# Low queries of an attention block subtracted by VectorE out of PSUM instead of by TensorE, and the first maxima of head group 1 moved

**Profile.** How to read it: one execution, slowest core, us unless ns; L and a number is a source line. 1 busy time by engine, 2 the same in 40 slices (tenths; PEclk the granted TensorE clock), 3 DMA queues, 4 the chain that set the end, 5 groups by cost and what they waited for, 6 DMA issues and landing times. The chain is left out here.

```text
span 1021.7 us, 25463 instructions
## 1 busy us (share of the span) xinstructions
PE 967.5 (95%) x7886; PEld 785.7 (77%) x7886; DVE 765.4 (75%) x3211; ACT 673.3 (66%) x1053; POOL 522.5 (51%) x483
## 2 busy tenths in 40 slices
PE   5499999999999999999999977999999999999997
PEld 4478788777778787787778755888888888888886
DVE  4688877787878788787778775677777777777775
ACT  3146456565656566565656555688888888888886
POOL 2138757575766667575757646433333333333330
PEclk9579989999999999999999988899999999999999
DMA  9634545444454635454454510000000000000000
GB/s 274 149 76 117 128 106 129 118 118 120 116 130 107 143 105 137 113 122 119 118 121 118 136 44 21 1 11 11 11 10 21 10 10 10 10 10 10 11 11 21
DMA packets 55152, 80.57 MB, mean 79 GB/s; under 512 B 9828, under 2 KB 40580, under 8 KB 55108
## 3 DMA queue, kind: packets, MB, share of 16 engines
q1 hardware_dynamic: 51892, 78.96, 30.7%
q10 hardware_dynamic: 3216, 1.07, 0.4%
HBM read 7.64 MB, written 4.19 MB: 12 GB/s over the span
## 5 line engine op out<-in xcount | busy, mean ns | idle before, releaser
L563 DVE CUSTOM_DVE_ANT_0 scores_q<-scores_q,mask 128x128 f32<-128x128 f32 x1008 | 323.3, 392 | 38.2 <-PE scores_q L868 29.9
L655 DVE TENSOR_TENSOR Qstack<-probs,Qstack 128x512 fp32r<-128x512 f32 x256 | 176.8, 691 | 91.9 <-ACT probs L511 90.5
L963 PE MATMUL bank<-Qstack 128*128 128x512 f32 x768 | 219.1, 394 | 4.6 <-DVE Qstack L655 4.5
L452 ACT ACTIVATE probs<-scores_k 128x1536 f32<-128x1536 f32 x126 | 183.1, 1453 | 59.0 <-PE scores_k L883 58.3
L328 POOL TENSOR_SCALAR_AFFINE_SELECT probs<-probs 128x512 f32<-128x512 f32 x256 | 158.3, 642 | 54.7 <-ACT probs L452 52.1
L963 PEld LDWEIGHTS bank<-Qstack 128*128 128x128 f32 x768 | 144.2, 189 | 38.6 <-issue 6.3
L509 ACT ACTIVATE Qstack<-scores_q,b_col 128x512 fp32r<-128x512 f32 x192 | 132.3, 689 | 45.0 <-PE scores_q L956 30.0
L563 DVE DVE_READ_ACCUMULATOR2_ANT qmax<- 128x1 f32 x1024 | 141.7, 138 | 0.7
L442 ACT ACTIVATE O<-bank 128x256 f32<-128x256 f32 x128 | 45.9, 382 | 130.1 <-PE bank L897 122.3
L511 ACT ACTIVATE probs<-scores_q,b_col 128x512 f32<-128x512 f32 x192 | 130.8, 681 | 0.0
L956 PE MATMUL scores_q<-q_hi,Qstack 128*128 128x512 f32 x384 | 123.9, 404 | 0.0
(11 more groups left out here) (160 smaller groups left out, 1746.3 us busy)
## 6 DMA issues: line engine op xcount, KB each, us to landing
Qstack<-q_hi SPq DMA_DIRECT2D x256, 128.0 KB, 2.3
Qstack<-q_lo SPq DMA_DIRECT2D x128, 128.0 KB, 2.3
rdb<-rden SPq DMA_DIRECT2D x128, 128.0 KB, 2.1
out<-probs SPq DMA_DIRECT2D x16, 256.0 KB, 2.3
w_raw<-in_L_ffn_w SPq DMA_DIRECT2D x1, 1024.0 KB, 10.8
X<-in_L_attn_x_bld SPq DMA_DIRECT2D x1, 768.0 KB, 6.7
probs<-in_L_attn_Wq SPq DMA_DIRECT2D x1, 512.0 KB, 4.2
probs<-in_L_attn_Wout SPq DMA_DIRECT2D x1, 512.0 KB, 8.0
```

What stands on the lines that cost most here:

```text
L452: act.activation(Pr[(NG * u + t) % PR][:, 0:PG], bank[:, :, :].rearrange("p a q -> p (a q)"), ACT.Exp).then_inc(exp_done, 1)
L563: ins = dve.tensor_tensor_reduce(part, part, late, 1.0, MASKED, ALU.add, ALU.max, qmax[:, G * t + j, min(a_, 1):min(a_, 1) + 1])
L655: dve.tensor_tensor(h_lo[k % NH], hid[k % NH], h_hi[k % NH].bitcast(F32), ALU.subtract).then_inc(hlo_done, 1)
L963: ins = pe.matmul(sum_banks[u][:, :], ws[:, k, :], hs[k % NH], start=(k == 0 and m == 0), stop=(k == HC - 1 and m == 2))
```

**Starting point.**

| | before |
|---|---|
| median of 3 runs | 1020.22 us (1019.86 to 1022.27) |
| the profiled execution | 1023.46 us, span 1021.7 us |
| TensorE busy | 967.5 us, 95% of the span, 7886 matmuls |
| VectorE busy | 765.4 us, 75% |
| ScalarE busy | 673.3 us, 66% |
| GpSimd busy | 522.5 us, 51% |
| mean granted TensorE clock | 0.969 of full speed |

**Computes.**

```python
def attention(x):                                  # x: layernormed, (32, 256, 128)
    q = einsum('bld,dhk->blhk', x, Wq)
    latent = einsum('bld,dc->blc', x, Wkv_down)    # 32 wide
    k = einsum('blc,chk->blhk', latent, Wk_up)
    v = einsum('blc,chk->blhk', latent, Wv_up)
    attn = einsum('bqhd,bkhd->bhqk', q, k) / sqrt(64)
    attn = softmax(where(causal, attn, min), axis=-1)
    y = einsum('bhqk,bkhd->bqhd', attn, v)
    return einsum('bqhd,hdo->bqo', y, Wout)

x = x + attention(layernorm(x))
f = layernorm(x)
logits = f @ gate_w.T + gate_b
gates = softmax(rms_scaled(logits) * rms_w / 0.5)
g = max(gates); norm_g = g / (g + 1e-6)
h = gelu(einsum('nd,edh->neh', f, w1) + b1)
x = x + ((einsum('neh,ehd->ned', h, w2) + b2) * norm_g).sum(experts)
```

**Patch.** The matmul with the negative identity, which subtracted the high queries from their own PSUM bank, and ScalarE's copy of what was left are gone. VectorE reads the bank and the high queries and writes the low ones. In VectorE's order these subtractions stand behind the maxima of group 1 (in the first two batches, between the token statistics), and the maxima of group 1 from the first score bank stand in front of the low latents.

```diff
@@ -60,7 +60,6 @@
         std = sb("std", [P, NT])
         rstd = sb("rstd", [P, NT])
         ident = sb("ident", [P, P])
-        neg_ident = sb("neg_ident", [P, P], F32R)
         w1_raw = sb("w1_raw", [P, E, FH])
         w2_raw = sb("w2_raw", [P, HC, D])
         banks = [keep.enter_context(nc.psum_tensor(f"bank{i}", [P, 512], F32)) for i in range(2)]
@@ -115,8 +114,8 @@
         xn_ready, xT_ready, xT_copied, xT_lo_done = sem("xn_ready"), sem("xT_ready"), sem("xT_copied"), sem("xT_lo_done")
         wlat_hi_done, wlat_done, A_lo_done = sem("wlat_hi_done"), sem("wlat_done"), sem("A_lo_done")
         lat_ready, lat_hi_done, lat_lo_done = sem("lat_ready"), sem("lat_hi_done"), sem("lat_lo_done")
-        q_ready, q_hi_done, q_rest, q_lo_done = sem("q_ready"), sem("q_hi_done"), sem("q_rest"), sem("q_lo_done")
-        neg_ready, rdb_in = sem("neg_ready"), sem("rdb_in")
+        q_ready, q_hi_done, q_lo_done = sem("q_ready"), sem("q_hi_done"), sem("q_lo_done")
+        rdb_in = sem("rdb_in")
         q_stacked = [[sem(f"q_stacked{i}_{t}") for t in range(NG)] for i in range(NBUF)]
         m_stacked = [sem(f"m_stacked{i}") for i in range(NBUF)]
         scores_ready, max_done = sem("scores_ready"), sem("max_done")
@@ -423,10 +422,9 @@
 
                         for t in range(NG):
                             act.wait_ge(q_stacked[before[1]][t], 16 * 3 * (before[0] + 1))
-                    for dst, ready, done in ((q_hi, q_ready, q_hi_done), (q_lo, q_rest, q_lo_done)):
-                        for k in range(2):
-                            act.wait_ge(ready, 2 * b + k + 1)
-                            act.activation(columns(dst, k), banks[1 - k][:, :], ACT.Copy).then_inc(done, 1)
+                    for k in range(2):
+                        act.wait_ge(q_ready, 2 * b + k + 1)
+                        act.activation(columns(q_hi, k), banks[1 - k][:, :], ACT.Copy).then_inc(q_hi_done, 1)
 
                 def stack_m(b, r, u):
 
@@ -547,11 +545,21 @@
                     dve.tensor_tensor(Ls[u][2 * C:KS, :], banks[0][2 * C:KS, 0:L], Ls[u][2 * C:KS, :].bitcast(F32),
                                       ALU.subtract).then_inc(lat_lo_done, 1)
 
-                def maxima(b, t):
+                def low_queries(b, before):
+
+                    if before is not None:
+                        for t in range(NG):
+                            dve.wait_ge(q_stacked[before[1]][t], 16 * 3 * (before[0] + 1))
+                    for k in range(2):
+                        dve.wait_ge(q_hi_done, 2 * b + k + 1)
+                        dve.tensor_tensor(columns(q_lo, k), banks[1 - k][:, :], columns(q_hi, k).bitcast(F32),
+                                          ALU.subtract).then_inc(q_lo_done, 1)
+
+                def maxima(b, t, some=(0, 1, 2)):
                     bank = query_banks(b, t)
                     if t == 0 and later(b, 1):
                         dve.wait_ge(mT_ready, b)
-                    for a_ in range(3):
+                    for a_ in some:
                         dve.wait_ge(scores_ready, 3 * (NG * b + t) + a_ + 1)
                         dve.sem_inc(maxima_begun, 1)
 
@@ -695,7 +703,6 @@
                 dve.tensor_tensor(wlat_lo[:, :, :], thrice, wlat_hi[:, :, :].bitcast(F32), ALU.subtract).then_inc(wlat_done, 1)
                 token_stats(0, 0, 0, FIRST)
                 dve.wait_ge(consts, 1)
-                dve.tensor_scalar(neg_ident[:, :], ident[:, :], -1.0, None, ALU.mult).then_inc(neg_ready, 1)
                 dve.wait_ge(rstd_done, 1)
                 normalize(0)
                 normalize(1)
@@ -704,10 +711,12 @@
                 dve.wait_ge(A_copied, 1)
                 dve.tensor_tensor(A_lo[:, :, :].rearrange("p h c -> p (h c)"), A_full,
                                   A_hi[:, :, :].rearrange("p h c -> p (h c)").bitcast(F32), ALU.subtract).then_inc(A_lo_done, 1)
+                low_queries(0, None)
                 token_stats(2, 2, SQ, SQ // 2)
                 low_latents(1, 1)
                 token_stats(3, 2, SQ + SQ // 2, SQ // 2)
                 token_stats(4, 3, 2 * SQ, SQ // 2)
+                low_queries(1, (0, 0))
                 dve.wait_ge(rstd_done, 2)
                 normalize(2)
                 dve.wait_ge(consts, 3)
@@ -725,12 +734,15 @@
                         invert_sums(i - 1)
                     for t in range(NG):
                         if ahead:
-                            maxima(i + 1, t)
+                            maxima(i + 1, t, (1, 2) if t == 1 and ahead >= 2 else (0, 1, 2))
                         if t == 0 and not later(i, 1):
                             for p in range(3):
                                 late_stats(p)
                         if t == 0 and ahead >= 2:
+                            maxima(i + 1, 1, (0,))
                             low_latents(i + 2, (u + 2) % NBUF)
+                        if t == 1 and ahead >= 2:
+                            low_queries(i + 2, turn(r, u, 1))
                         if t == 1 and ahead == 1:
                             small_weights()
                         if t == 2 and ahead == 2:
@@ -846,12 +858,6 @@
                                             start=(m == 0 and t % 2 == 0), stop=(m == 2), skip_group_check=True)
                     ins.then_inc(q_ready, 1)
 
-                def queries_rest(b, k):
-
-                    pe.wait_ge(q_hi_done, 2 * b + k + 1)
-                    pe.matmul(banks[1 - k][:, :], neg_ident[:, :], columns(q_hi, k), start=False, stop=True,
-                              skip_group_check=True).then_inc(q_rest, 1)
-
                 def scores(b, t, u, some=(0, 1, 2)):
 
 
@@ -992,9 +998,6 @@
                 queries(0, 0)
                 pe.wait_ge(lat_lo_done, 1)
                 queries(0, 1)
-                pe.wait_ge(neg_ready, 1)
-                queries_rest(0, 0)
-                queries_rest(0, 1)
                 weights_vo()
                 pe.wait_ge(q_lo_done, 2)
                 transpose_x(1)
@@ -1003,8 +1006,6 @@
                 queries(1, 0)
                 pe.wait_ge(lat_lo_done, 2)
                 queries(1, 1)
-                queries_rest(1, 0)
-                queries_rest(1, 1)
                 pe.wait_ge(ones_set, 1)
                 pe.wait_ge(vo_copied, 1)
                 for t in range(NG):
@@ -1027,9 +1028,6 @@
                                 scores(i + 1, t, u1, (2,) if ahead >= 2 else (0, 1, 2))
                             else:
                                 scores(i + 1, t, u1, (0, 1))
-                            if t == 2 and ahead >= 2:
-                                queries_rest(i + 2, 0)
-                                queries_rest(i + 2, 1)
                         if t == 0:
                             if later(i, 1):
                                 pe.wait_ge(rden_done, i)
```

**Outcome.** New time over old: 1.0289, so slower.

| | before | after |
|---|---|---|
| median | 1020.39 us (1019.86 to 1022.27, 4 runs) | 1051.04 us (1048.26 to 1051.62, 4 runs) |
| ratio | | 1.0289 (95% interval 1.0266 to 1.0312) |
| span of the profiled execution | 1021.7 us | 1046.5 us |
| mean granted TensorE clock | 0.969 | 0.948 |

The account below looks back on a forecast made before the run. The prediction took TensorE to bound each 17.57 us batch; 0.38 us saved in each of 30 batches (11.4 us) plus about 1 us before the first took 1020.2 to 1007.8, stated as 1007.5 us, range 1000 to 1017 us.

Parts of the forecast that it names:

- TensorE bounds the batch: Steady batches between about 65 and 640 us: TensorE busy 17.20 of 17.57 us, VectorE 14.01, ScalarE 10.34.
- two matmuls less: Two 128x512 matmuls, one before each half of the low queries, leave each batch; they occupy TensorE about 0.43 us.
- VectorE's two subtractions: Two 128x512 subtractions add about 1.3 us per batch on VectorE (load 15.3 us), against up to 1.7 us of idle time.
- The banks: PSUM banks freed no later than before: both subtractions can end near 402.4 us, against weighing that began at 402.36.
- The transpose of the maxima: At 407.33 us, right after the last maxima: TensorE arrives 0.4 us earlier, VectorE hardly any, so some saving is lost.
- the tenth of 0.43 us: Share of the matmul saving per batch expected to be lost at the transpose of the maxima.
- The sum: Whole kernel: 0.38 us times 30 batches is 11.4 us, plus about 1 us before the first batch; 12.4 us off 1020.2.
- The 1 us before the first batch: Ahead of the first batch TensorE no longer waits for high copies, estimated to save about 1 us.
- The strongest way to the other side: Subtractions waiting for ScalarE's high copy delay later maxima about 1 us, holding the transpose each batch: about 1035 us; slower 0.08.

**Why the prediction was wrong.**

The kernel became slower, 1051.04 us against 1020.39 us (ratio 1.0289), where I had forecast 1007.5 us. The main cause is not in the work that the change moves. In the attention part each engine's program is a loop that goes round once per three batches. VectorE's loop body grew from 317 to 334 instructions and came to lie a little further on, so that it no longer stays loaded as a whole, and at seven branches back to the top VectorE waits for its own code: 3.2 to 3.8 us idle where 1.2 to 1.3 us is usual. TensorE waits for VectorE's reciprocal behind that (2.2 to 2.8 us still, 0.28 usual), and its granted clock drops to 0.50 for 6.8 to 10.2 us. The seven batches with such a branch take 21.76 to 23.43 us instead of 17.22, 38 us in all. Against that stand about 10.5 us that the 30 batches gain, and 3.6 us of a long batch that the kernel before had in its profiled execution and the changed one had not; the two profiled spans differ by 24.8 us. Three runs show the cause:

- With VectorE's waits for the stacking transfers taken out, which ScalarE has already made, the loop has 326 instructions and all the work; the kernel took 1010.29 us beside 1021.52 us for the kernel before, and the instruction queue fell from 30 packets between 200 and 540 us to 1.
- With the changed kernel's loop as it is, but 98 idle instructions ahead of it, it took 1014.22 us, some 3.4 us of them for the idle instructions, and the packets fell to 1 as well.
- With 45 idle instructions ahead of the loop of the kernel before, and nothing else, that kernel rose to 1041.75 us, with 30 packets between 200 and 540 us where it had none.

Point by point:

- **TensorE bounds the batch, and two matmuls less save some 0.4 us of it.** Right. Batches without the branch went from 17.57 us to between 17.20 and 17.23 (forecast: 0.38 us less), TensorE's busy time in one from 17.20 to 16.78 us, and a batch took 17.13 us when the repeated waits were gone as well.
- **VectorE's two subtractions cost 1.3 us and can partly be hidden in its idle time.** Right: 1.29 us for the pair, VectorE busy 15.22 of 17.22 us, and the 0.84 us of idle time before the low latents gone. The banks did come free in time: the weighing began 1.6 us after the first high copy (415.44 to 417.06 us), against 2.5 us before (399.86 to 402.36 us). How much hangs on it was not in the prediction: with the moved maxima put back behind the low latents a batch took 17.71 us and the kernel 1027.38 us, against 1010.29 us with them in front.
- **The transpose of the maxima is the doubtful place.** Where it waits, it waits 0.25 us (3.2 us over 13 times between 200 and 540 us; 5.0 us over 20 times with the repeated waits gone), which is more than the tenth of 0.43 us that I had set aside for it. Other waits of TensorE became shorter, so that its idle time per batch rose only from 0.37 us (17.57 less 17.20) to 0.44 us (17.22 less 16.78) in the changed kernel. The sum of the waits came out about right, their place did not.
- **The sum: 0.38 us times 30 batches, and 1 us before the first.** This is the step that failed. It took one steady batch and multiplied it, as if each batch cost the same whatever the program around it. One term was missing, the fetch of VectorE's loop code at each branch, and it was over three times the gain: 38 us against 11.4. The 1 us before the first batch was small too: the first transpose of the maxima came at 49.8 us instead of 50.0.
- **The strongest way to the other side: the subtractions push the maxima back in every batch, about 1035 us.** Wrong mechanism. The side came true, but the short batches show no such delay, and with the code in place the same work is 1.1% faster than before.

What a stall costs by itself, and what the clock adds, can be read from the kernel before with its loop shifted: a batch with the stall and the clock at full took 19.27 us instead of 17.57, one with the clock at half for 6.8 us in it 21.81 us. The stall alone is 1.70 us, the slower clock 2.54 us more. In the changed kernel the same two made 4.5 to 6.2 us of each long batch.

That the code's place is the cause is shown by the shifts. Where what stays loaded ends is not shown but worked out. Counted in VectorE's recorded instructions from the start, the loop lies at 504 to 838 in the changed kernel and at 532 to 849 in the kernel before with 45 idle instructions, and both stall; at 487 to 804 in the kernel before, at 496 to 822 with the repeated waits out, at 497 to 823 with the maxima back as well, and at 602 to 936 with 98 idle instructions it does not. The Trainium skill, in "Advanced Engine Details and Errata", ISA Cache, gives two lines of 256 instructions for the engines other than TensorE. An estimate from that page and these counts: all six places agree with it if a line ends between 823 and 838, as the two that stall then reach into three lines and the other four into two. The packets here, of 8192 bytes and five per trip, fit blocks of 128 instructions as well, if four are held and the loop touches four while a fifth is fetched ahead; the six places do not tell the two apart.

**What to carry to other kernels.**

When a change adds instructions to an engine's loop, or ahead of it, look at the loop branch first. An idle time that ends with "issue" at the top of the body, and packets on the instruction queue in a stretch where there were none, were the signs here that the loop no longer stays loaded: the two kernels that stalled had both, with 30 packets between 200 and 540 us, and the other four had no such idle time and at most one packet. Repeated waits are code too: one that another engine has already made can be dropped, and here that was worth 41 us (1051.04 to 1010.29 us), nearly all of it because the loop then stayed loaded. And judge an idea by its undisturbed batches before giving it up, since the total here said 3% slower, and where the loop stayed loaded the same work was about 1% faster.

**What the runs showed that I had not expected.**

- 45 idle semaphore instructions ahead of a loop slow a kernel by 2% (1041.75 against 1021.52 us), though they run once and cost no time there: the first transpose of the maxima stayed at 50.0 us.
- 98 of them turn a kernel that is 2.9% slower into one that is 0.7% faster.
- The same stall does not always bring the clock down. In the kernel before with its loop shifted, TensorE was kept waiting at each of seven branches for about the same time (1.85 to 2.14 us); after two of them the granted clock stayed at 1.00 (batches of 19.27 and 19.31 us), after two it was at half for 3.4 us (20.51 and 20.27 us), and after three for 6.8 to 10.2 us (22.03, 21.81 and 23.07 us).
